# x put into PSUM by ScalarE, counts by small matmuls, and one more pass expanded by TensorE in a graph layer

**Profiler page.** The page is one execution under the profiler, slowest core; times in us unless marked ns, Lnnn a source line. Parts: engine busy times, 40 slices in busy tenths (PEclk is TensorE's granted clock), DMA queues, the critical chain, the costliest instruction groups (busy, mean ns, idle before and its releaser), DMA issues.

```text
span 660.1 us, 9989 instructions
## 1 busy us (share of the span) xinstructions
PE 608.1 (92%) x2977; PEld 212.2 (32%) x2977; DVE 478.8 (73%) x1242; ACT 347.3 (53%) x507; POOL 430.3 (65%) x481
## 2 busy tenths in 40 slices
PE   5998799999999999999999999999999999996671
PEld 1322533333323333233323333332333333231220
DVE  5698425799986666799986677776877768663586
ACT  4777165564556556655665555546455454653220
POOL 3403777777776777777777777777677777777100
PEclk9999599999999999999999999999999999999796
DMA  5314434342345234623552354346336422222122
GB/s 185 111 44 143 132 72 122 91 128 51 78 119 156 55 86 129 155 49 86 134 150 53 86 163 108 83 119 155 84 72 167 111 71 57 71 71 51 33 80 78
DMA packets 53351, 65.85 MB, mean 100 GB/s; under 512 B 10800, under 2 KB 47728, under 8 KB 53296
## 3 DMA queue, kind: packets, MB, share of 16 engines
q1 hardware_dynamic: 31776, 44.08, 21.6%
q0 software_dynamic: 13600, 7.94, 8.4%
q10 hardware_dynamic: 7920, 13.18, 7.4%
HBM read 52.03 MB, written 13.12 MB: 99 GB/s over the span
## 4 chain that ended last, share of the span: by engine, by line
POOL 63%; issue 23%; PE 8%; DVE 2%; ACT 2%; DMA 1%; POOLq 0%; ACTq 0%; DVEq 0%
POOL gathered L715 42%; POOL gathered L718 19%; PE h_ps L519 2%; PE h_ps L502 2%; PE h_ps L528 2%; ACT h L418 1%; POOL pool_mark L701 1%; DMA x_in<-in_xT 1%; DVE picks L956 1%; ACT h L411 1%; PE z_ps L563 0%; DMA gathered<-in_x,dst_of 0%; PE z_ps L560 0%; PE z_ps L569 0%; DVE arena L975 0%
## 5 line engine op out<-in xcount | busy, mean ns | idle before, releaser
L715 POOL DMA_INDIRECT gathered<-in_x,src_of x288 | 283.6, 985 | 89.8 <-issue 89.5
L418 ACT ACTIVATE h<-h_ps,w_sb 128x928 f32<-128x928 f32 (+1 forms) x144 | 151.7, 1054 | 217.7 <-PE h_ps L519 217.7
L519 PE MATMUL h_ps<-h,w_sb 64*128 64x464 f32 (+1 forms) x576 | 155.2, 615 | 5.0 <-ACT h L418 3.8
L718 POOL DMA_INDIRECT gathered<-in_x,dst_of x128 | 127.2, 994 | 43.7 <-issue 43.7
L528 PE MATMUL h_ps<-h,w_sb 128*64 128x464 f32 (+1 forms) x576 | 146.8, 588 | 2.0 <-ACT h L427 1.7
L411 ACT ACTIVATE h<-h_ps,w_sb 128x928 f32<-128x928 f32 (+1 forms) x72 | 75.9, 1054 | 51.9 <-PE h_ps L510 35.9
L956 DVE TENSOR_SCALAR picks<-node_of_col,rel_of 127x352 f32<-127x352 f32 x288 | 100.0, 408 | 0.0
L965 DVE STREAM_TRANSPOSE arena<-z_ps 128x352 f32<-128x352 f32 x72 | 38.4, 534 | 69.3 <-PE z_ps L569 69.0
L427 ACT ACTIVATE h<-h_ps,w_sb 128x464 f32<-128x464 f32 x108 | 69.7, 645 | 12.1 <-PE h_ps L528 12.0
L519 PEld LDWEIGHTS h_ps<-h,w_sb 64*128 64x128 f32 x576 | 45.3, 187 | 64.9 <-issue 39.6
L502 PE MATMUL h_ps<-x_in,w_sb 64*128 64x464 f32 x216 | 57.4, 609 | 6.7 <-DMA x_in<-in_xT 6.7
(11 more groups left out here) (117 smaller groups left out, 515.5 us busy)
## 6 DMA issues: line engine op xcount, KB each, us to landing
out<-arena SPq DMA_DIRECT2D x72, 176.0 KB, 2.1
x_in<-in_xT ACTq DMA_DIRECT2D x54, 232.0 KB
x_block<-in_x_blocks SPq DMA_DIRECT2D x72, 174.0 KB
spread<-lists_of_groups SPq DMA_DIRECT2D x40, 256.0 KB
x_nodes<-in_x_groups SPq DMA_DIRECT2D x40, 174.0 KB
gathered<-in_x,src_of POOLq DMA_INDIRECT x288
gathered<-in_x,dst_of POOLq DMA_INDIRECT x128
z_e<-in_dst_rows SPq DMA_DIRECT2D x1, 489.0 KB, 4.4
```

Of the source, the lines that this page charges most:

```text
L418: act.activation(h2[:, u, :, 0:n], h2_ps[:, :, 0:n], ACT.Relu, bias=b2).then_inc(h2_ready, 1)
L519: pe.matmul(h2_ps[:, j, 0:n], w2[64 * j:64 * j + 64, :], h1[64 * j:64 * j + 64, o % 2, u, 0:n], start=True, stop=True).then_inc(h2_done, 1)
L715: pool.indirect_dma_start(gathered[:, i % RING_G, 0, t, :], None, x[:, :], bass.IndirectOffsetOnAxis(src_of[:, g:g + 1], 0)).then_inc(tile ...
L718: pool.indirect_dma_start(gathered[:, i % RING_G, 1, t, :], None, x[:, :], bass.IndirectOffsetOnAxis(dst_of[:, g:g + 1], 0)).then_inc(tile ...
```

**Old kernel.**

- median of 3 runs: 663.82 us (662.42 to 664.93)
- the profiled execution's own time: 661.89 us
- its span in the profile: 660.1 us
- TensorE (PE) busy: 608.1 us, 92%
- VectorE (DVE) busy: 478.8 us, 73%
- GpSimd (POOL) busy: 430.3 us, 65%
- ScalarE (ACT) busy: 347.3 us, 53%
- chain of waits that ended last: POOL 63%, issue 23%, PE 8%, DVE 2%, ACT 2%
- DMA: 65.85 MB, 100 GB/s mean

**Reference program.**

```python
def _layernorm(x, axis=-1, eps=1e-05):
    m = jnp.mean(x, axis=axis, keepdims=True)
    v = jnp.var(x, axis=axis, keepdims=True)
    return (x - m) / jnp.sqrt(v + eps)
...
    # x (100000, 32); W1 (64, 64), W2 (64, 128), W3 (128, 64), W4 (64, 32)
    x_j = x[j_idx]
    x_i = x[i_idx]
    msg = jnp.concatenate([x_i, x_j - x_i], axis=-1)
    h = jax.nn.relu(msg @ W1 + b1)
    h = jax.nn.relu(h @ W2 + b2)
    h = jax.nn.relu(h @ W3 + b3)
    m = h @ W4 + b4
    s = jax.ops.segment_sum(m, i_idx, num_segments=N_NODES)
    cnt = jax.ops.segment_sum(jnp.ones((m.shape[0],), m.dtype), i_idx, num_segments=N_NODES)
    return s / jnp.maximum(cnt, 1.0)[:, None]
...
    x = _layernorm(x + _L0_gnn_ref(...), axis=-1)
```

**Patch.**

- The tail's sums begin with `place_x`, a copy by ScalarE of the block of x (padded to 352 columns on the host) into `z_ps`; the matmuls of the tail add to it. One matmul (`z_opened`) opens the bank at the start. The matmul of x by `centre` is gone, and ScalarE squares y (centred) instead of z.
- eps is no longer added in b4c: for each pass VectorE makes `row_marks` and `chunk_marks`, TensorE forms the count of extras of each node by 16 matmuls of 32 x 11 outputs (`counts`), ScalarE squares them (`square_counts`), and VectorE adds them to the sum of squares (`add_counts`).
- Pass 16 joins `FROM_NODES`.
- VectorE makes the picks two tails ahead, in a ring of three; the tail's sums come after the second half of layer 2 rather than before it; rings of x_in (5 to 4) and node rows (4 to 3) shrink.

```diff
-    FROM_NODES = [i in (0, 1, 2, 3, 5, 7, 9, 11, 13, 15) for i in range(ITERS)]
+    FROM_NODES = [i in (0, 1, 2, 3, 5, 7, 9, 11, 13, 15, 16) for i in range(ITERS)]
-    RING_H, RING_X, RING_B = 15, 5, 3
+    RING_H, RING_X, RING_B = 15, 4, 3
-    RING_Z, RING_S, RING_Y, RING_O, RING_E, RING_G, RING_N, RING_P = 3, 2, 7, 2, 2, 3, 4, 4
+    RING_Z, RING_S, RING_Y, RING_O, RING_E, RING_G, RING_N, RING_P = 3, 2, 7, 3, 2, 3, 3, 4
...
-                    while subs < len(SUBS) and SUB_AT[subs] <= s + 4:
+                    while subs < len(SUBS) and SUB_AT[subs] <= s + 2:
...
+            def square_counts(i):
+                act.wait_ge(counts_done, i + 1)
+                wait(act, square_summed, QUADS * (i - 1))
+                act.activation(count_square[:, i % 2, :, :].rearrange("p m c -> p (m c)"),
+                               x_ps[:, 0, 0:QUADS * CHUNKS], ACT.Square, bias=eps_root[:, 0:1],
+                               scale=(D * EPS) ** 0.5).then_inc(counts_ready, 1)
+
+            def place_x(b):
+                act.wait_ge(block_loaded[b % RING_B], 16 * (b // RING_B + 1))
+                act.wait_ge(z_opened, 1)
+                wait(act, z_taken, b)
+                act.activation(z_ps[:, 0, 0:COLS], x_block[:, b % RING_B, :], ACT.Copy).then_inc(x_placed, 1)
...
                 if real(s - 1):
                     relu_h3(s - 1, 1)
+                if s in TAIL_OF:
+                    place_x(TAIL_OF[s])
                 if real(s + 1):
                     relu_h1(s + 1)
...
+            def counts(i):
+                pe.wait_ge(marks_ready, i + 1)
+                pe.wait_ge(zx_taken, i + 1)
+                for t in range(TILES):
+                    m, q = t // QUADS, t % QUADS
+                    lo = CHUNKS * m
+                    last = pe.matmul(x_ps[D * q:D * q + D, 0, lo:lo + CHUNKS], row_marks[:, t, :], chunk_marks[:, t, :],
+                                     start=True, stop=True)
+                last.then_inc(counts_done, 1)
...
             def tail_sums(b):
-                wait(pe, z_taken, b)
+                pe.wait_ge(x_placed, b + 1)
                 pe.wait_ge(extras_ready, b // QUADS + 1)
...
-                              picks[:, b % RING_O, q, :], start=True, stop=False)
-                pe.wait_ge(block_loaded[b % RING_B], 16 * (b // RING_B + 1))
-                pe.matmul(z_ps[:, 0, 0:GROUP], centre[:, :], x_block[:, b % RING_B, :], start=False, stop=False)
+                              picks[:, b % RING_O, q, :], start=False, stop=False, skip_group_check=True)
...
+                if real(s):
+                    layer2(s, 1)
                 if s in TAIL_OF:
                     tail_sums(TAIL_OF[s])
                 if real(s):
-                    layer2(s, 1)
                     layer3(s, 0)
                 if real(s - 1) and ITEMS[s - 1][0] == "X":
                     extras_out(ITEMS[s - 1][1])
+                if real(s - 2) and ITEMS[s - 2][0] == "X":
+                    counts(ITEMS[s - 2][1])
...
+            def mark_places(i):
+                wait(dve, counts_done, i)
+                steps.settle()
+                steps.up(dve.tensor_tensor(row_marks[:, :, :], row_of[:, TILES * i:TILES * (i + 1)].unsqueeze(2).to_broadcast([P, TILES, D]),
+                                           node_of_col[:, 0:D].unsqueeze(1).to_broadcast([P, TILES, D]), ALU.is_equal))
+                dve.tensor_tensor(chunk_marks[:, :, :],
...
             def take_z(b):
                 dve.wait_ge(z_done, 2 * (b + 1))
-                wait(dve, square_ready, b - RING_Z + 1)
...
+            def add_counts(b):
+                dve.wait_ge(counts_ready, b // QUADS + 1)
+                steps.settle()
+                dve.tensor_tensor(square_sum[:, b % 4, :], square_sum[:, b % 4, :], count_square[:, b // QUADS % 2, b % QUADS, :],
+                                  ALU.add).then_inc(square_summed, 1)
...
-                ahead = TAIL_OF.get(s + 1)
+                ahead = TAIL_OF.get(s + 2)
```

More of the change, by code:

```diff
@@ L222, in gnn_program @@
         bands = sb("bands", [P, GROUPS, 3])
+        chunk_of = sb("chunk_of", [P, GROUPS])
+        row_of = sb("row_of", [P, GROUPS])
+        whole = sb("whole", [P, PASS_GROUPS], I32)
+        chunk_int = sb("chunk_int", [P, PASS_GROUPS], I32)
+        row_marks = sb("row_marks", [P, TILES, D])
+        chunk_marks = sb("chunk_marks", [P, TILES, CHUNKS])
+        count_square = sb("count_square", [P, 2, QUADS, CHUNKS])
+        eps_root = sb("eps_root", [P, 1])
         x_in = sb("x_in", [P, RING_X, WIDE])
-        x_block = sb("x_block", [P, RING_B, GROUP])
+        x_block = sb("x_block", [P, RING_B, COLS])
         x_nodes = sb("x_nodes", [P, RING_N, QUADS, BAND])
@@ L290, in gnn_program @@
         rows_ready = sem("rows_ready")
+        x_placed, z_opened = sem("x_placed"), sem("z_opened")
+        z_centred = sem("z_centred")
+        marks_ready, counts_done, counts_ready = sem("marks_ready"), sem("counts_done"), sem("counts_ready")
         centred_in = sem("centred_in")
@@ L310, in gnn_program @@
         end_std_ready, end_ready, end_stored = sem("end_std_ready"), sem("end_ready"), sem("end_stored")
-        POOL_CONSTS, DVE_SETS = 16, 5
+        POOL_CONSTS, DVE_SETS = 16, 6
         def take_way(eng):
@@ L432, in squares @@
             def squares(b):
-                act.wait_ge(z_taken, b + 1)
+                act.wait_ge(z_centred, b + 1)
                 wait(act, square_summed, b - RING_S + 1)
-                act.activation(square[:, b % RING_S, :], z[:, b % RING_Z, :], ACT.Square).then_inc(square_ready, 1)
+                act.activation(square[:, b % RING_S, :], y[:, b % RING_Y, :], ACT.Square).then_inc(square_ready, 1)
+            def square_counts(i):
[9 more added lines that the diff above has]
+                act.activation(z_ps[:, 0, 0:COLS], x_block[:, b % RING_B, :], ACT.Copy).then_inc(x_placed, 1)
             def roots(b):
@@ L456, in act_step @@
                     roots(TAIL_OF[s - 3])
+                if real(s - 2) and ITEMS[s - 2][0] == "X":
+                    square_counts(ITEMS[s - 2][1])
             relu_h1(0)
@@ L468, in _ @@
             with act.If(way == 1):
+                act.wait_ge(dve_set, DVE_SETS)
                 for s in range(BEFORE_BRANCH, LAST + 4):
@@ L530, in extras_in @@
             def extras_in(i):
-                wait(pe, zx_taken, i)
+                wait(pe, counts_ready, i)
                 pe.matmul(x_ps[:, 0, :], centre[:, :], pair[:, i % 2, 1, :], start=True, stop=False).then_inc(centred_in, 1)
@@ L569, in tail_self @@
                     pe.matmul(z_ps[64 * u:64 * u + 64, 0, 0:GROUP], w4c[:, :], h3[:, u, lo:lo + GROUP],
-                              start=False, stop=True).then_inc(z_done, 1)
+                              start=False, stop=True, skip_group_check=True).then_inc(z_done, 1)
             def transposed_lists(p):
@@ L622, in _ @@
             with pe.If(way == 1):
+                pe.wait_ge(block_loaded[0], 16)
+                pe.matmul(z_ps[:, 0, 0:COLS], ident[:, :], x_block[:, 0, :], start=True, stop=True).then_inc(z_opened, 1)
                 pe.wait_ge(dve_set, DVE_SETS)
@@ L769, in _ @@
             dve.memset(tile_x[:, :], 0.0).then_inc(dve_set, 1)
+            dve.memset(eps_root[:, :], (D * EPS) ** 0.5).then_inc(dve_set, 1)
             steps.up(dve.memset(centre[:, :], 0.0))
@@ L812, in _ @@
                                               in1=w4_pair.rearrange("p (j f) -> p j f", f=D), op0=ALU.mult, op1=ALU.add))
-            steps.up(dve.scalar_tensor_tensor(out=b4c[:, :], in0=b4_sum[:, :].to_broadcast([P, D]), scalar=-1.0 / D,
-                                              in1=base_row[:, 0:D], op0=ALU.mult, op1=ALU.add))
+            dve.scalar_tensor_tensor(out=b4c[:, :], in0=b4_sum[:, :].to_broadcast([P, D]), scalar=-1.0 / D,
+                                     in1=base_row[:, 0:D], op0=ALU.mult, op1=ALU.add).then_inc(dve_set, 1)
             steps.settle()
-            dve.tensor_scalar(b4c[:, :], b4c[:, :], EPS ** 0.5, None, ALU.add).then_inc(dve_set, 1)
             dve.tensor_scalar(not_last[:, :], not_last[:, :], float(SLOTS), None, ALU.is_lt).then_inc(dve_set, 1)
@@ L888, in take_lists @@
                                                   in1=bands[:, G * p:G * (p + 1), 2], op0=ALU.is_ge, op1=ALU.subtract))
+                steps.up(dve.tensor_copy(whole[:, :], rel))
+                steps.settle()
+                steps.up(dve.tensor_scalar(chunk_int[:, :], whole[:, :], 5, None, ALU.logical_shift_right))
+                steps.settle()
+                steps.up(dve.tensor_copy(chunk_of[:, G * p:G * (p + 1)], chunk_int[:, :]))
+                steps.settle()
+                steps.up(dve.scalar_tensor_tensor(out=row_of[:, G * p:G * (p + 1)], in0=chunk_of[:, G * p:G * (p + 1)],
+                                                  scalar=-float(D), in1=rel, op0=ALU.mult, op1=ALU.add))
             keys_of(0)
@@ L929, in choose_third @@
```

(29 more changed lines are left out.)

**Forecast.** The prediction took GpSimd's gathers to set when the last pass begins, with TensorE some 11 us behind. From 663.8 us it took 20 for gathers and added 2 for the last tails: 646 us, range 637 to 662.

**Effect.** Faster: a run takes 2.6% less time than it did.

| | before | after |
|---|---|---|
| median of 4 runs | 664.38 us (662.42 to 666.45) | 647.45 us (646.1 to 648.45) |
| ratio, 95% interval | | 0.9744 (0.9708 to 0.978) |
| the profiled execution: its time, its span | 661.89 us, 660.1 us | 648.45 us, 646.7 us |
| PE, DVE, ACT, POOL busy | 608.1, 478.8, 347.3, 430.3 us | 569.4, 514.6, 378.7, 420.4 us |

The account below looks back on a forecast made before the run.

Parts of the forecast that it names:

- The two bounds: Start of the last pass: GpSimd's gathers set it, with TensorE only some 11 us behind.
- 16 gathers of 1.24 us: GpSimd's queue before the last pass: pass 16's gathers go, saving 20 us, the largest saving the change can realise.
- TensorE must come 9 us earlier: TensorE's work before the last pass: it must end 20 - 11 = 9 us earlier to keep up with GpSimd.
- the 16 us that the prediction counted: TensorE's net saving before the last pass, by which it would be in time by 7 us.
- each of the two terms: Whole kernel: 20 us saved by fewer gathers, and 2 us added in the last tails.
- -54 us for the x_block matmul: TensorE, some 68 tails before the last pass: losing this matmul, 0.79 us in each, saves 54 us.
- +4 us for four expansions: TensorE before the last pass: it gains four expansions of 1.06 us each.
- +34 us for the small matmuls: TensorE, 17 passes: 32 records a pass at 0.06 us, so 2 us a pass.
- "a few us" of stalls: Tails: ScalarE's copy, between VectorE's transpose and the next tail's sums, ahead of the first layer's relu, costs a few us.
- The way to the other side: Small matmuls cost 49 us, the copy holds relus 34 us, TensorE ends 33 us later: about 685 us; chance of slower 0.10.
- The last tails: Last tails, limited by VectorE: the added sum costs 1 to 2 us.

**Why the prediction was right, and where its terms were not.**

**The main cause.** GpSimd's queue of indirect gathers set when the last pass of extras could begin, and TensorE stood 11 us behind it. Handing pass 16 to TensorE took 16 gathers away, and the last gather ended 17.2 us earlier (595.7 us instead of 612.9). The relief of TensorE (its matmul of the x block in every tail was replaced by a copy that ScalarE makes) let it follow: it was done with its other work at 596.2 us instead of 605.2. Neither half does it alone. With neither the kernel takes 663 to 666 us (medians of three sets of runs); with the relief alone it took 666.5 us and TensorE waited 16.3 us for the last gather; with pass 16 alone on the old kernel it took 653.4 us, and TensorE began the last pass 15.4 us after the gathers were done, against 3.6 us both before and after the change; with both it takes 647.5 us.

**The two bounds, point by point.** The prediction said that GpSimd is on the path, that 16 gathers of 1.24 us bring 20 us, and that TensorE must come 9 us earlier for that. This was right in kind and nearly in size. The last gather came 17.2 us earlier and not 20, since the others ran a little slower (993 and 998 ns in the mean against 985 and 994, about 2.7 us over 400 of them). TensorE came 9.0 us earlier, just what was asked of it, and not the 16 us that the prediction counted; it still waited 3.0 us. The forecast time was 663.8 - 20 + 2 = 646 us. In the two profiled executions it is 661.9 - 17.2 + 3.8 = 648.5 us: each of the two terms was 2 to 3 us too good. The medians lie closer to the forecast, since they fell by 16.9 us and these two executions by 13.4; so much differs from one execution to the next, and that much of the nearness is luck.

**The step that failed: how TensorE's saving comes about.** The forecast had -54 us for the x_block matmul, +4 us for four expansions, +34 us for the small matmuls and "a few us" of stalls, net 16 us. Two terms were wrong, one too high and one too low by about as much, and it was luck that they nearly cancelled.

- The small matmuls were sized at 2 us a pass, from the nearest row with 32 columns of weights. They take 0.37 us a pass in the timeline, 6 us over 17 passes: 28 us too much in the sum. That is 12 ns a record where 60 were taken. The prediction started from the picks matmul (0.73 us for 8 records of 352 columns) and let its cost a record fall by only a third at 11 columns. Worked out by columns it would have been near: the x block's matmul fills 0.79 us with 2 records of 348 columns, 1.1 ns a column, and by that 32 records of 11 columns take an estimated 0.40 us even one after another. The Trainium skill, "TensorE: Matmul & The Clock Gate", section "Part 3: Packing small matmuls — row/col tiling", says that matmuls placed on different 32 x 32 tiles of the array run concurrently. By that rule, the trace of the picks matmuls agrees, since four of them, each on its own 32 columns of the array, take 0.73 us and the one x block matmul on all 128 takes 0.79. For the small matmuls no run separates this overlap from their few columns.
- The stalls were sized at a few us. TensorE's idle time from 100 to 580 us grew from 3.9 to 26.6 us, and the first pass of extras began at 93.4 us instead of 86.0. Of -54 + 4 + 6 = -44 us, 30 us went there (22.7 and 7.4), 9 us arrived, and about 5 us are not accounted for by these rows.

**Where the stalls come from.** At the start TensorE stood 6.0 us at its second expansion of node rows. VectorE had waited 6.8 us for the fourth list of node rows, because the ring of them has three places now and the fourth loads only after the first expansion. With VectorE's order there changed, and pass 14 expanded too, TensorE's waits for VectorE's part of the expansions fell from 8.6 to 5.7 us, and the first and the last pass of extras began 4.4 and 4.8 us earlier in the one profiled execution. The medians of the two kernels do not settle it.

From 100 to 580 us the 26.6 us are waits for the relu of layer 2 (8.8 us in 17 places; before, the list shows none), for the transposed rows of the extras (7.7 us in 4), for the lists' transposition (6.3 us in 2, where before it was 1.3), for ScalarE's copy (2.6 us in 4) and for an expansion (1.1 us, as before). Once in this stretch VectorE itself waited 4.2 us for a gather, so a part of the second item is GpSimd's queue. The first and the fourth hang together. ScalarE's copy can only run once VectorE has transposed the tail before, and TensorE's sums wait for it. With pass 14 expanded too and the sums put back in front of the second half of layer 2, the waits for the copy up to the last pass grew from 2.6 to 25.0 us and those for the relu fell from 9.1 to 0.8. The kernel took 662.8 us instead of 643.6. So the new place of the sums costs some waits for relus and saves more waits for the copy. The prediction did not mention this move, and 19 us hang on it.

**The way to the other side** that the prediction named had the small matmuls at 0.09 us a record and the copy holding the relus 0.5 us in each tail, 685 us. The first did not occur (0.012 us a record). Waits for relus did come, but 8.8 us of them from 100 to 580 us and not 34 by the last pass. They nearly vanished (0.8 us) with the copy kept and the sums put back, so the new place of the sums has at least a part in them. The other half of the hand-over, the sums waiting for the copy, is what that place hides.

**The last tails** were forecast to cost 1 to 2 us more by VectorE's added sum; the stretch from the last gather to the end cost 3.8 us more. One step of VectorE there takes 4.17 us instead of 3.79 (transposes at 621.07 and 625.24 us, against 641.20 and 644.99 before), and it took 4.17 us too with TensorE at its full clock. Beside that TensorE ran its last three tails at its lower clock: the picks matmul took 1.40 us instead of 0.80, after a wait of 2.93 us that used to be 1.4 to 1.5. With filler matmuls behind the last tails, whose result nobody reads, two of the three ran at the full clock, and the stretch from the last pass's first sums to the end took 41.1 us instead of 43.0 (39.3 before). So about half of the growth goes with the clock and half does not, by one execution of each.

**Not settled.** The picks made two tails ahead were not tried alone. Before the change no wait of TensorE for picks shows in its list of waits, so nothing in the traces asks for them in mid-run. Nor was the new work of VectorE (its busy time from 100 to 580 us rose from 369.9 to 409.7 us) tried apart from the rest; how much of TensorE's waits for transposed rows and lists comes from it stays open.

**What to carry to other kernels.**

When two engines' lists end within some us of each other, a change must shorten both, and the gain ends where the second of them becomes the later one. Here GpSimd's gathers ended 17 us earlier and TensorE's work 9 us, with 11 us of slack between them, and the kernel gained 17; the relief of TensorE alone gave nothing, and the shorter queue of GpSimd alone gave 12. Ask of each step of an engine's list what it waits for in its new place: a copy moved to another engine brings a hand-over with it, and work put between can hide it. Size a small matmul by its columns before taking a price per record from a wide one. And look at the start, where rings that are one place shorter than the first burst make the engines take turns.

**What the runs showed of the hardware.**

- Sixteen fp32 matmuls of 128 x 32 by 128 x 11 (32 records of 181 ns in the mean) start within 0.37 us, 12 ns a record. Four fp32 matmuls of 128 x 32 by 128 x 352, on four column positions, take 0.73 us together, and one of 128 x 128 by 128 x 348 takes 0.79 us.
- TensorE's granted clock in the last tails was 0.54 after the change (620 to 634 us) and 1.00 before (634 to 648 us). 0.54 is close to the lower of its two levels, 1.2 GHz for 2.4 GHz. TensorE had waited 2.93 us before the first slow tail; in the last tails of before, with the x_block matmul, it never waited over 1.5 us. With fillers between the tails two of the three slow ones ran at the full clock. The Trainium skill, "TensorE: Matmul & The Clock Gate", section "What's actually happening", says that a gate sets the clock by how busy the engine has lately been; by that rule, the trace agrees.
- GpSimd's gathers vary from run to run by themselves: the same 400 ended at 595.7 us in one profile and at 591.2 us in another, with means of 993 and 998 against 990 and 981 ns. Where the gathers are the bound, some us of spread in the kernel's time come from this.
